# Two input tiles of an attention layer transposed on VectorE in 32x32 blocks in place of TensorE, with new instruction orders

### Which function is being tuned?

```python
q = (x @ Wq + bq); k = (context @ Wk + bk); v = (context @ Wv + bv)      # 16 heads of 16
scores = einsum('bhqd,bhkd->bhqk', q, k) / sqrt(16)
attn = softmax(where(j < i, scores, -1e30)); attn[:, :, 0, :] = 0
a = einsum('bhqk,bhkd->bhqd', attn, v) @ Wo + bo
x = layer_norm(x + a, ln1_g, ln1_b)
out = layer_norm(x + relu(x @ W1 + b1) @ W2 + b2, ln2_g, ln2_b)
```

### Which lines change?

The loads of x and context no longer bring one token row of 1 KB to each partition. Four DMAs a tile, one for each quadrant of 32 partitions, bring pieces of 64 features (256 bytes) of 32 tokens. One VectorE instruction then transposes every 32x32 block of the 128x512 tile into `x_flip` or `c_flip` in SBUF; ScalarE and VectorE take `hi` and `lo` from there and not from PSUM. This leaves the features in another order over the partitions, so the rows of Wq, Wk and Wv are loaded in that order, as four DMAs each. The eight TensorE transposes of x and context in each group go, and with them two holders of the `ps_dense` banks; the TensorE transposes of probabilities and of the normalised result stay. `bv_row` is kept once instead of twice and `b2_row` lies in `h_f32` at first. The orders of all five engines are new, and the iterations run from -5 to NG+5 in place of -3 to NG+4. Of the orders the diff shows SyncE's and TensorE's here.

```diff
-ITERATIONS = range(-3, NG + 5)
-
-BANK = {"xT": 2, "zT": 0, "v": 1, "q": 1, "cT": 0, "f1_0": 1, "k": 0, "f1_1": 2, "f1_2": 0, "f1_3": 0,
-        "wo": 1, "f2": 2}
-
-HELD_BY = {"f1_1": ("f2", 1), "xT": ("f1_1", 4), "f2": ("xT", -4), "zT": ("cT", -3), "k": ("zT", 3),
-        "f1_2": ("k", -3), "f1_3": ("f1_2", 0), "cT": ("f1_3", 4), "f1_0": ("q", -3), "v": ("f1_0", 2),
-        "wo": ("v", -1), "q": ("wo", 3)}
+ITERATIONS = range(-5, NG + 6)
+
+BANK = {"zT": 2, "v": 0, "q": 2, "f1_0": 2, "k": 0, "f1_1": 1, "f1_2": 2, "f1_3": 0, "wo": 1, "f2": 1}
+
+HELD_BY = {"zT": ("q", -3), "f1_0": ("zT", 0), "f1_2": ("f1_0", 0), "q": ("f1_2", 4), "k": ("v", 2),
+        "f1_3": ("k", -3), "v": ("f1_3", 2), "f1_1": ("f2", 1), "wo": ("f1_1", 1), "f2": ("wo", -1)}
...
-        c_v = ctx_in.rearrange("(g b) s d -> g s b d", b=GB)
+        x_blocks = x.rearrange("(g b) (o t) (j n) -> g j t (b o) n", b=GB, t=32, j=4)
+        c_blocks = ctx_in.rearrange("(g b) (o t) (j n) -> g j t (b o) n", b=GB, t=32, j=4)
...
-        x_tok = sb("x_tok", [P, GB, D])
-        c_tok = sb("c_tok", [P, GB, D])
+        x_tok = sb("x_tok", [P, GT // 32, KC * 32])
+        c_tok = sb("c_tok", [P, GT // 32, KC * 32])
+        x_flip = sb("x_flip", [P, KC, GT])
+        c_flip = sb("c_flip", [P, KC, GT])
...
             def load_x(g):
                 if exists(g):
-                    need(sp, full["xT"], g)
-                    sp.dma_start(x_tok[:], x_v[g]).then_inc(s_x, 16)
+                    need(sp, s_xflip, g)
+                    for j in range(4):
+                        sp.dma_start(x_tok[32 * j:32 * j + 32], x_blocks[g, j]).then_inc(s_x, 16)
 
             def load_c(g):
                 if exists(g):
-                    need(sp, full["cT"], g)
-                    sp.dma_start(c_tok[:], c_v[g]).then_inc(s_c, 16)
+                    need(sp, s_cflip, g)
+                    for j in range(4):
+                        sp.dma_start(c_tok[32 * j:32 * j + 32], c_blocks[g, j]).then_inc(s_c, 16)
...
             def load_weight(i):
-                dram_v = WEIGHTS[i][0].rearrange("(c p) n -> p c n", p=P)
-                for raw, c, n in RAW[i]:
-                    sp.dma_start(raw, dram_v[:, c:c + n, :]).then_inc(s_w[i], 16)
+                if i < 3:
+                    rows = WEIGHTS[i][0].rearrange("(j c d) n -> j d c n", j=4, c=KC)
+                    for j in range(4):
+                        sp.dma_start(RAW[i][0][0][32 * j:32 * j + 32], rows[j]).then_inc(s_w[i], 16)
+                else:
+                    dram_v = WEIGHTS[i][0].rearrange("(c p) n -> p c n", p=P)
+                    for raw, c, n in RAW[i]:
+                        sp.dma_start(raw, dram_v[:, c:c + n, :]).then_inc(s_w[i], 16)
 
             def iteration(it):
-                store(it - 4)
-                spill_k(it + 1, 1)
-                stack_k(it + 1, 0)
-                stack_k(it + 1, 1)
-                next_x(it + 3)
-                next_c(it + 3)
-                load_residual(it)
-                stack_q(it + 2, 0)
-                spill_k(it + 2, 0)
-                stack_q(it + 2, 1)
+                stack_k(it + 2, 0)
+                next_c(it + 4)
+                stack_q(it + 3, 0)
+                load_residual(it + 1)
+                stack_q(it + 3, 1)
+                spill_k(it + 3, 0)
+                spill_k(it + 3, 1)
+                store(it - 2)
+                next_x(it + 5)
+                stack_k(it + 3, 1)
...
-            def x_transpose(g):
-                if exists(g):
-                    pe.wait_ge(s_x, 16 * (g + 1))
-                    transposes(g, "xT", x_tok)
-
-            def c_transpose(g):
-                if exists(g):
-                    pe.wait_ge(s_c, 16 * (g + 1))
-                    transposes(g, "cT", c_tok)
...
-                    pe.wait_ge(taken["xT"], g + 1)
+                    pe.wait_ge(s_xlo, g + 1)
...
             def iteration(it):
                 scores(it, 0)
+                probs_transpose(it - 1, 4)
+                z_transpose(it - 2)
                 ff_down(it - 3, 2)
-                z_transpose(it - 2)
+                scores(it, 1)
                 probs_transpose(it - 1, 5)
-                scores(it, 1)
                 ff_down(it - 3, 3)
                 ff_up(it - 2, 0)
+                scores(it, 2)
                 probs_transpose(it - 1, 6)
-                scores(it, 2)
+                k_project(it + 1)
+                scores(it, 3)
                 ff_up(it - 2, 1)
-                k_project(it + 1)
                 probs_transpose(it - 1, 7)
-                scores(it, 3)
-                v_project(it)
-                x_transpose(it + 2)
-                probs_transpose(it, 0)
                 ff_up(it - 2, 2)
                 scores(it, 4)
                 attend(it - 1)
+                probs_transpose(it, 0)
+                ff_up(it - 2, 3)
+                scores(it, 5)
                 probs_transpose(it, 1)
-                scores(it, 5)
+                out_project(it - 1)
+                scores(it, 6)
                 probs_transpose(it, 2)
-                ff_up(it - 2, 3)
-                scores(it, 6)
-                out_project(it - 1)
+                q_project(it + 2)
+                v_project(it)
                 ff_down(it - 2, 0)
+                scores(it, 7)
                 probs_transpose(it, 3)
-                c_transpose(it + 2)
-                scores(it, 7)
-                q_project(it + 2)
                 ff_down(it - 2, 1)
-                probs_transpose(it, 4)
...
+            def round_hi(dst, flip, g, s_flip, s_done, reader, done):
+                act.wait_ge(s_flip, g + 1)
+                need(act, reader, done)
+                nc.scalar.activation(dst[:, 0].rearrange("p c t -> p (c t)"), flip[:].rearrange("p c t -> p (c t)"),
+                                     ACT.Copy).then_inc(s_done, 1)
 
             def x_hi(g):
                 if exists(g):
-                    take_hi("xT", xT, g, full["q"], g)
+                    round_hi(xT, x_flip, g, s_xflip, s_hi["xT"], full["q"], g)
 
             def c_hi(g):
                 if exists(g):
-                    take_hi("cT", cT[g % 2], g, full["v"], g - 1)
+                    round_hi(cT[g % 2], c_flip, g, s_cflip, s_hi["cT"], full["v"], g - 1)
...
+            def flip_blocks(flip, tok, g, s_loaded, s_lo, s_flip):
+                dve.wait_ge(s_loaded, 16 * 4 * (g + 1))
+                need(dve, s_lo, g)
+                nc.vector.transpose(flip[:].rearrange("p c (o t) -> p o c t", t=32),
+                                    tok[:].rearrange("p o (c n) -> p o c n", c=KC)).then_inc(s_flip, 1)
+
+            def x_flips(g):
+                if exists(g):
+                    flip_blocks(x_flip, x_tok, g, s_x, s_xlo, s_xflip)
+
+            def c_flips(g):
+                if exists(g):
+                    flip_blocks(c_flip, c_tok, g, s_c, s_clo, s_cflip)
+
+            def rest_lo(dst, flip, g, s_done, s_lo):
+                dve.wait_ge(s_done, g + 1)
+                nc.vector.tensor_tensor(dst[:, 1].rearrange("p c t -> p (c t)"), flip[:].rearrange("p c t -> p (c t)"),
+                                        f32(dst[:, 0].rearrange("p c t -> p (c t)")), ALU.subtract).then_inc(s_lo, 1)
 
             def x_lo(g):
                 if exists(g):
-                    take_lo("xT", xT, g)
+                    rest_lo(xT, x_flip, g, s_hi["xT"], s_xlo)
                     if g == 0:
                         scale_bq()
                         split_weight(1)
 
             def c_lo(g):
                 if exists(g):
-                    take_lo("cT", cT[g % 2], g)
+                    rest_lo(cT[g % 2], c_flip, g, s_hi["cT"], s_clo)
...
```

More of the change, by code:

```diff
@@ L84, in encoder_layer @@
         b1_col = sb("b1_col", [P, FC])
-        bv_row = sb("bv_row", [P, GB, D])
+        bv_row = sb("bv_row", [P, D])
         bo_row = sb("bo_row", [P, D])
@@ L88, in encoder_layer @@
         be1_row = sb("be1_row", [P, D])
-        b2_row = sb("b2_row", [P, D])
         g2_row = sb("g2_row", [P, D])
@@ L151, in encoder_layer @@
         s_c1 = sem("offset_row_summed")
+        s_xflip = sem("x_transposed")
+        s_cflip = sem("c_transposed")
+        s_xlo = sem("xT_lo")
+        s_clo = sem("cT_lo")
         s_x = sem("x_loaded")
@@ L203, in encoder_layer @@
         RAW += [[(t[:], i * GB, GB) for i, t in enumerate((u1, u2, y_b2, o_tok))]]
-        ROWS = [(bv, bv_row[:, b, :]) for b in range(GB)] + [
-            (bo, bo_row[:]), (ln1_g, g1_row[:]), (ln1_b, be1_row[:]), (b2, b2_row[:]), (ln2_g, g2_row[:]),
+        b2_row = h_f32[:, 0, 0, :]
+        ROWS = [
+            (bv, bv_row[:]), (bo, bo_row[:]), (ln1_g, g1_row[:]), (ln1_b, be1_row[:]), (b2, b2_row), (ln2_g, g2_row[:]),
             (ln2_b, be2_row[:])]
@@ L393, in k_project @@
                 if exists(g):
-                    pe.wait_ge(taken["cT"], g + 1)
+                    pe.wait_ge(s_clo, g + 1)
                     weights_split(g, 1)
```

(75 more changed lines are left out.)

### What did one profiled run look like?

How to read it: one execution, slowest core, us unless ns; L and a number is a source line. 1 busy time by engine, 2 the same in 40 slices (tenths; PEclk the granted TensorE clock), 3 DMA queues, 4 the chain that set the end, 5 groups by cost and what they waited for, 6 DMA issues and landing times.

```text
span 1720.3 us, 54531 instructions
## 1 busy us (share of the span) xinstructions
PE 1671.8 (97%) x17184; PEld 1644.4 (96%) x17184; DVE 1326.0 (77%) x6616; ACT 1529.8 (89%) x5889; POOL 1364.4 (79%) x1358
## 2 busy tenths in 40 slices
PE   5799999999999999999999999999999999999996
PEld 4699999999999999999999999999999999999996
DVE  5777787787787887877877877777777777777774
ACT  2899999999999999999999999999999999999993
POOL 2478888888888888888888888888888888888886
PEclk8899999999999999999999999999999999999998
DMA  7654664665655664665664654664664664664530
GB/s 193 135 113 113 131 127 114 132 125 120 129 124 115 132 132 110 131 126 115 131 135 108 130 137 105 130 139 107 125 140 107 126 140 106 127 137 114 109 66 26
DMA packets 202622, 209.12 MB, mean 122 GB/s; under 512 B 26976, under 2 KB 177504, under 8 KB 202336
## 3 DMA queue, kind: packets, MB, share of 16 engines
q1 hardware_dynamic: 202336, 205.63, 55.2%
HBM read 104.87 MB, written 50.33 MB: 90 GB/s over the span
## 4 chain that ended last, share of the span: by engine, by line
PE 95%; DVE 2%; ACT 1%; issue 1%; DMA 1%; SPq 0%; POOL 0%; POOLq 0%; ACTq 0%; DVEq 0%
PE ps_dense L344 32%; PE ps_dense L354 31%; PE ps_probsT L459 13%; PE ps_scores L449 7%; PE ps_att L473 7%; PE ps_dense L327 5%; ACT probs L528 1%; SPq L238 0%; DVE probs L658 0%; DMA k_stack<-k_spill 0%; DVE ps_scores L691 0%; DMA probs<-in_L_xattn_Wq_dram 0%; DVE h_f L761 0%; DMA k_spill<-kT 0%; ACT u L604 0%
## 5 line engine op out<-in xcount | busy, mean ns | idle before, releaser
L888 POOL TENSOR_TENSOR probs<-probs,recip 128x512 f32<-128x512 f32 x512 | 532.6, 1040 | 312.3 <-DVE recip L685 312.1
L528 ACT ACTIVATE probs<-ps_scores,negmax 128x128 f32<-128x128 f32 x2048 | 736.2, 401 | 7.1 <-DVE negmax L691 6.8
L691 DVE CUSTOM_DVE_ANT_0 ps_scores<-ps_scores,mask 128x128 f32<-128x128 f32 x2048 | 532.5, 323 | 186.0 <-PE ps_scores L449 185.9
L528 ACT ACTIVATION_READ_ACCUMULATOR probs<-ps_scores,negmax 128x1 f32 x2048 | 496.7, 243 | 0.0
L344 PE MATMUL ps_dense<-zT,w 128*128 128x256 f32 x3072 | 418.6, 286 | 4.5 <-DVE h_f L761 3.9
L354 PE MATMUL ps_dense<-w,hT 128*128 128x256 f32 x3072 | 405.9, 282 | 0.0
L344 PEld LDWEIGHTS ps_dense<-zT,w 128*128 128x128 f32 x3072 | 383.6, 189 | 5.5 <-issue 4.3
L354 PEld LDWEIGHTS ps_dense<-w,hT 128*128 128x128 f32 x3072 | 381.8, 189 | 0.0
L896 POOL TENSOR_TENSOR hT<-h_f,hT 128x512 fp32r<-128x512 f32 x256 | 326.6, 1286 | 6.4 <-DVE h_f L761 6.1
L540 ACT ACTIVATE probsT<-ps_probsT 128x508 f32<-128x508 f32 x512 | 326.1, 637 | 0.0
L459 PE MATMUL ps_probsT<-ident,probs 128*128 128x128 f32 x2048 | 311.6, 275 | 0.1
(11 more groups left out here) (77 smaller groups left out, 2319.6 us busy)
## 6 DMA issues: line engine op xcount, KB each, us to landing
q_stack<-qT SPq DMA_DIRECT2D x768, 64.0 KB, 2.0
k_stack<-k_spill SPq DMA_DIRECT2D x384, 128.0 KB, 4.6
k_spill<-kT SPq DMA_DIRECT2D x128, 256.0 KB, 2.7
x_tok<-in_x_dram SPq DMA_DIRECT2D x64, 256.0 KB, 6.0
c_tok<-in_ctx_dram SPq DMA_DIRECT2D x64, 256.0 KB, 4.3
x_res<-in_x_dram SPq DMA_DIRECT2D x64, 256.0 KB, 4.4
out_dram<-o_tok SPq DMA_DIRECT2D x64, 256.0 KB, 2.4
probsT<-in_L_xattn_W_dram SPq DMA_DIRECT2D x1, 1024.0 KB, 8.5
```

What stands on the lines that cost most here:

```text
L528: last = nc.scalar.activation(probs[:, m % 4, i, :], ps_scores[m % 2][:, i, :], ACT.Exp, bias=negmax[:, m % 4, i:i + 1], scale=-1.0, accum ...
L691: last = nc.vector.tensor_tensor_reduce(ps_scores[m % 2][:, i, :], ps_scores[m % 2][:, i, :], mask[:], -1.0, -MASKED, ALU.add, ALU.min, ac ...
L888: nc.gpsimd.tensor_tensor(probs[:, m % 4], probs[:, m % 4], recip[:, m % 4, :].unsqueeze(2).broadcast_to([P, 4, S]), ALU.mult)\
```

### How long did it take before?

| what | value |
|---|---|
| time, median of 3 runs | 1724.32 us (1721.5 to 1725.61) |
| the profiled execution: time, span | 1722.11 us, 1720.3 us |
| mean granted TensorE clock | 0.989 of full |
| busy: PE (TensorE matmul) | 1671.8 us, 97% |
| busy: ACT (ScalarE) | 1529.8 us, 89% |
| busy: POOL (GpSimd) | 1364.4 us, 79% |
| busy: DVE (VectorE) | 1326.0 us, 77% |
| chain that ended last | PE 95%, DVE 2%, ACT 1% |
| all 16 DMA engines, dynamic queue | 202,336 packets, 205.63 MB, 55.2% |
| one x_tok load of 256 KB, issue to landing | 6.0 us median |

### What was expected?

The prediction took TensorE to bound the kernel, with ScalarE next: 1724 us, less 55 for the removed transposes, plus 10 for ScalarE's waits and 2 for the lead-in, gave 1681 us, range 1664 to 1712.

### What happened to the run time?

Change in run time: -2.9%.

The kernel after took 1674.26 us (median of 4 runs, 1673.52 to 1674.59) beside 1723.79 us before (median of 4 runs); the ratio is 0.9713, 95% interval 0.9701 to 0.9725. The profiled execution has a span of 1672.8 us, 47.5 us less than before.

A forecast was written before the change was run, and what follows sets the result against it.

The forecast's parts named there:

- TensorE bounds the kernel, and the removed transposes are worth 0.86 us a group, 55 us: Steady stretch: TensorE busy 400 of 400 us; four transposes take 0.43 us each for x and context, 55 us over 64 groups.
- A block transpose on VectorE takes 0.6 us and hides in its idle time: VectorE, each group: two block transposes add 1.2 us, against over 5 us a group of idle time (21%).
- ScalarE's roundings get 0.15 us longer each: ScalarE, each group: two roundings read SBUF, adding 0.3 us a group; about 0.7 us to spare is left.
- ScalarE's waits for TensorE give back 0.15 us a group, 10 us: ScalarE waits for TensorE at several places in each group, so some gain is lost there: 0.15 us a group, 10 us.
- The lead-in costs 2 us: Kernel start: the first projection waits for load, block transpose, rounding and rest, costing perhaps 2 us.
- The sum of 1681 us: Whole kernel: 1724 us less 55 for transposes, plus 10 for ScalarE's waits and 2 for the lead-in.
- The DMA engines fill from 56% to some 70%: Loads: 1,024 packets of a tile that had 256 fill the DMA engines to some 70%; nothing charged, as loads are issued early.
- The way to the other side: Small pieces delay q and k stacks; first scores wait 1.3 us a group, 83 us, ending at 1752 us; slower 0.09.

### Why the prediction came out as it did

The main cause of the outcome: TensorE is busy without a gap, and the change takes eight transposes a group off it. The kernel with eight transposes a group put back, all else kept, took 1729.8 us against 1674.3, so the whole gain went. The new orders are what lets all of it show: with the old orders and the new loads and block transposes the kernel took 1703.6 us, and a group was 0.48 us shorter than before in place of 0.88.

- **TensorE bounds the kernel, and the removed transposes are worth 0.86 us a group, 55 us.** Right. A group is 0.88 us shorter, 55.7 us over 63 groups.
- **A block transpose on VectorE takes 0.6 us and hides in its idle time.** Near: 0.71 us, two a group. VectorE went from 315 to 357 busy us of 400 and TensorE lost nothing to it. Part of the rise was not forecast: the subtraction of the high part, now from two SBUF tiles, took 1.02 us for x and 0.82 for context, where it took 0.69 from PSUM. With no GpSimd pass beside it, it takes 0.69 from SBUF as well.
- **ScalarE's roundings get 0.15 us longer each.** Too high: 0.62 us for x against 0.63 before, and 0.74 for context against 0.65. The price was taken from another ScalarE operation of another shape.
- **ScalarE's waits for TensorE give back 0.15 us a group, 10 us.** This step failed. In the kernel after the loss is not there: TensorE is busy 400 of 400 us with ScalarE at 386, and a group gained 0.88 us where the transposes had taken 0.86. The step took idle time that is small for a loss, without a wait that ends at TensorE. With 0.73 us more ScalarE work a group, less than the 0.88 us that it idled, 11.6 us came on top, a quarter of that work. So some of ScalarE's last idle time can't be used for nothing, but the change itself lost none there.
- **The lead-in costs 2 us.** This failed too, in size: the first attention matmuls come 10.7 us later. The prediction looked at the chain of the first tile alone, and there it was near: the first q product starts at 13.7 us, where it started at 12.3. Behind it, four DMAs in place of one for each of five loads, and again for the second x and context tiles, less one load of a row, put 20 more issues, about half a microsecond each, on SyncE ahead of the first q stacks. With 22 issues moved to ScalarE's queue the kernel took 1669.3 us, 4.9 us less. With the old orders and the new loads the first attention matmuls still came 9.7 us later than before, so the late start does not need the new order. What it is beyond the issues is open.
- **The sum of 1681 us was 7 us too high**, because misses partly cancelled, which is luck. The forecast had 10 us for ScalarE that did not come and 8.7 us too little for the lead-in; the end of the kernel is 2.5 us shorter, the groups gained 0.7 us more over the run, and the profiled run of the kernel before, from which these differences are taken, lay 2.2 us under the 1724 us of the sum.
- **The DMA engines fill from 56% to some 70%.** They went to 62%. With the old orders, where the pieces follow the k stacks at once, they stood at 69% with the same packets. The mean packet takes 55.2% x 16 x 1720.3 / 202,336 = 75 ns before and 59.1% x 16 x 1672.8 / 306,784 = 52 ns after.
- **The way to the other side: late q and k stacks stall the first scores of each group.** It did not happen in the kernel after, but it was the right danger. With the old orders and the new transposes and loads the kernel took 1703.6 us, and the first scores waited for k stacks in most groups, 0.27 us a group on average. The removed transposes had covered that time. The pieces have a part in it: the last k stack took 6.1 us to land where it took 5.7 before. Moving the pieces away from behind the k stacks, and the x transpose later with them, did not help (1731.2 us), as the k stacks were then issued 0.8 us later. So k's whole way through DRAM had to fit, and with the new orders it does, with 2.0 us to spare. The prediction gave the orders no part in the sum; by the run with the old ones they are worth 29 us once the transposes are gone.

On the packets, the Trainium skill, page "DMA: Bandwidth & Descriptors", section "Why small descriptors are slow (HBM only)", gives a 256-byte descriptor a fixed overhead of about 27%. The trace can't separate that overhead, and shows little of it: the packets are half as many again for the same bytes, and the time that all of them took rose by 4% (59.1% of 1672.8 us against 55.2% of 1720.3). With the same packets and the old orders it rose by 18% (65.8% of 1699.2 us), so what else is under way weighs more here than the size of the pieces.

### What carries over to other kernels?

Where one engine is busy without a gap, price a removal by the start-to-start time of what is removed, and expect all of it only if every round trip that the removed work covered still fits: measure the time from a DMA's last issue to its reader on either side. A load split into four is also four issues on one queue. In the steady stretch of this kernel, with the new orders, that cost nothing, but in the lead-in it showed: 22 issues of about half a microsecond, moved to another queue, gave back 4.9 us. Idle time of a second engine that has become small is a limit, not yet a loss; but not all of it is free, as extra work for 0.73 of ScalarE's 0.88 idle us a group cost a quarter of itself.

### What did the runs show of the hardware?

VectorE's subtraction of two SBUF tiles and a GpSimd pass stretch each other when they overlap. In the kernel after they take 0.69 and 1.28 us where they do not meet. Rows of a group where they do:
```profile
862.15 0.81 DVE L725 TENSOR_TENSOR cT<-c_flip,cT 128x512 fp32r<-128x512 f32 x1
862.37 1.73 POOL L956 TENSOR_TENSOR y_b<-y_b,be_row 128x512 f32<-128x512 f32 x1
```
In the run with the old orders the same subtraction fell on another GpSimd pass and took 1.49 us in 58 of 64 groups. The Trainium skill, page "SBUF — State Buffer", section "SBUF: two separate sides", says that a VectorE operation with two SBUF inputs and a GpSimd operation that reads SBUF take turns on a shared pair of ports, each for a whole instruction. These rows agree that one holds up the other: 0.45 us for the GpSimd pass, up to 0.80 us for VectorE's. The block transposes, with one SBUF input, kept to 0.70 to 0.71 us.
